# Three buffers instead of two for the split queries and keys, and loops over chunks written out

### What is the reference?

```python
x = x + _L0_attn_a_ref(_layernorm(x), w_qkv, w_proj)          # 16 heads of 8, causal, rope
x = x + _L0_ffn_ref(_layernorm(x), router_w, w1_all, w2_all)  # 8 experts, the top 2
x = x + _L0_attn_b_ref(_layernorm(x), wq, bq, wk, bk, wv, bv, wo, bo, rot_cos, rot_sin)
x = x + _L0_ffn_ref(_layernorm(x), router_w, w1_all, w2_all)
...
qkv = x @ w_qkv
q, k, v = jnp.split(qkv, 3, axis=-1)
q = q * cos + _rotate_half(q) * sin
k = k * cos + _rotate_half(k) * sin
att = jnp.einsum('bhtd,bhsd->bhts', q, k) * scale
```

### What does the change do?

The tile of split parts gets three buffers, and each buffer a store signal of its own, so that the chunk that waits for a buffer is three behind the one that stored from it, not two. Since a buffer's number is now the chunk's number modulo three, the loops over chunks are written out in full, in the projections and in the feed-forwards, which use the same helper.

```diff
+SPLITS = 3
...
 def chunks(engine, steps, ahead=1):
-    pairs = (CHUNKS - 1 - ahead) // 2
-    steps(0, 0)
-    with engine.Fori(0, pairs) as i:
-        for k in (1, 2):
-            steps(i, k)
-    for k in range(2 * pairs + 1, CHUNKS):
+    for k in range(CHUNKS):
         steps(0, k)
...
-                    src = parts[:, p, s, r * CHUNK:(r + 1) * CHUNK]
+                    src = parts[:, k % SPLITS, s, r * CHUNK:(r + 1) * CHUNK]
...
-                    sp.dma_start(dst, src).then_inc(stored[p], 16)
+                    sp.dma_start(dst, src).then_inc(stored[k % SPLITS], 16)
...
-            for p in range(2):
-                sp.sem_inc(stored[p], 16)
+            for signal in stored:
+                sp.sem_inc(signal, 16)
...
-                act.wait_ge(stored[p], i * STORES + (k // 2 * STORES + 16))
+                act.wait_ge(stored[k % SPLITS], k // SPLITS * STORES + 16)
                 for s in range(2):
                     act.wait_ge(full_ready, i * 4 + (2 * k + s + 1 + FULL_FROM))
-                    act.copy(parts[:, p, s, 0:CHUNK], full[:, p, s, :]).then_inc(part1, 1)
+                    act.copy(parts[:, k % SPLITS, s, 0:CHUNK], full[:, p, s, :]).then_inc(part1, 1)
...
-                    for p in range(2):
-                        sp.wait_ge(stored[p], STORES * (CHUNKS // 2) + 16)
+                    for n, signal in enumerate(stored):
+                        sp.wait_ge(signal, STORES * len(range(n, CHUNKS, SPLITS)) + 16)
...
-        parts = sb("qk_split", [P, 2, 2, PARTS * CHUNK], BF16)
+        parts = sb("qk_split", [P, SPLITS, 2, PARTS * CHUNK], BF16)
```

More of the change, by code:

```diff
@@ L304, in third_parts @@
                     pool.wait_ge(part2, i * 4 + (2 * k + s + 1))
-                    pool.tensor_tensor(parts[:, k % 2, s, 2 * CHUNK:3 * CHUNK], rest[:, k % 2, s, :],
-                                       parts[:, k % 2, s, CHUNK:2 * CHUNK], ALU.subtract).then_inc(part3, 1)
+                    pool.tensor_tensor(parts[:, k % SPLITS, s, 2 * CHUNK:3 * CHUNK], rest[:, k % 2, s, :],
+                                       parts[:, k % SPLITS, s, CHUNK:2 * CHUNK], ALU.subtract).then_inc(part3, 1)
             def steps(i, k):
@@ L337, in second_parts @@
                     act.wait_ge(rest1, i * 4 + (2 * k + s + 1))
-                    act.copy(parts[:, k % 2, s, CHUNK:2 * CHUNK], rest[:, k % 2, s, :]).then_inc(part2, 1)
+                    act.copy(parts[:, k % SPLITS, s, CHUNK:2 * CHUNK], rest[:, k % 2, s, :]).then_inc(part2, 1)
             for k in first_chunks:
@@ L387, in rests @@
                     dve.wait_ge(part1, i * 4 + (2 * k + s + 1))
-                    dve.tensor_tensor(rest[:, p, s, :], full[:, p, s, :], parts[:, p, s, 0:CHUNK],
+                    dve.tensor_tensor(rest[:, p, s, :], full[:, p, s, :], parts[:, k % SPLITS, s, 0:CHUNK],
                                       ALU.subtract).then_inc(rest1, 1)
@@ L1531, in layer @@
                    "iota": iota_sb[:, :].rearrange("p (u e) -> p u e", e=EXPERTS)}
-        parts = sb("qk_split", [P, 2, 2, PARTS * CHUNK], BF16)
+        parts = sb("qk_split", [P, SPLITS, 2, PARTS * CHUNK], BF16)
         def signals(name):
-            return ([sem(f"{name}_stored{p}") for p in range(2)], [sem(f"{name}_loaded{q}") for q in range(QUADS)])
+            return ([sem(f"{name}_stored{p}") for p in range(SPLITS)], [sem(f"{name}_loaded{q}") for q in range(QUADS)])
         def first_loads(qk, loaded, causal):
```

### What does the profiler show before the change?

One profiled execution on the slowest core, in us unless ns is written; L12 is line 12 of the kernel. 1 busy time (PEld: TensorE's weight loads), 2 busy tenths in 40 slices (PEclk: granted clock), 3 DMA queues, 4 the chain that ended last, 5 costly groups with the idle time before them and its releaser, 6 DMA issues. The chain is left out here.

```text
span 1624.3 us, 33833 instructions
## 1 busy us (share of the span) xinstructions
PE 1519.5 (94%) x11680; PEld 664.9 (41%) x11680; DVE 1357.3 (84%) x3342; ACT 1163.1 (72%) x2360; POOL 287.2 (18%) x545
## 2 busy tenths in 40 slices
PE   6689999999999899984999999999999999998998
PEld 3324444444444366752233333333333333334766
DVE  6788888888888268885999999999999999963787
ACT  4517777767767767754288887888788878886776
POOL 5712222222222211134002000000000000001110
PEclk9759999999999999987599999999999999998999
DMA  5431111211111000019441111111111111000000
GB/s 154 131 95 32 38 57 32 61 33 53 40 33 32 2 1 1 0 29 140 76 106 32 32 31 32 32 32 31 31 31 32 31 31 24 11 3 1 14 19 20
DMA packets 102278, 65.60 MB, mean 40 GB/s; under 512 B 63448, under 2 KB 87128, under 8 KB 102128
## 3 DMA queue, kind: packets, MB, share of 16 engines
q1 hardware_dynamic: 102128, 63.67, 17.7%
HBM read 46.06 MB, written 17.56 MB: 39 GB/s over the span
## 5 line engine op out<-in xcount | busy, mean ns | idle before, releaser
L1259 DVE TENSOR_REDUCE ab_maxima<-ab_psA 128x1 f32<-128x512 f32 x1024 | 632.6, 683 | 24.0 <-PE ab_psA L1314 20.5
L1217 ACT ACTIVATE ab_weights<-ab_psB 128x512 f32<-128x512 f32 x1024 | 528.4, 602 | 107.7 <-PE ab_psB L1365 107.5
L1217 ACT ACTIVATE aa_weights<-aa_psB 128x512 f32<-128x512 f32 (+1 forms) x640 | 303.3, 560 | 89.5 <-PE aa_psB L1365 89.1
L1365 PE MATMUL ab_psB<-Q,K 64*128 64x512 bf16 x2048 | 271.7, 377 | 0.1
L1387 PE MATMUL ab_psO<-ab_weights,ab_values 128*9 128x512 f32 x2048 | 267.8, 595 | 0.4 <-ACT ab_weights L1217 0.4
L1259 DVE TENSOR_REDUCE aa_maxima<-aa_psA 128x1 f32<-128x512 f32 (+2 forms) x384 | 226.3, 640 | 48.9 <-PE aa_psA L1314 47.8
L1314 PE MATMUL ab_psA<-K,Q 64*128 64x512 bf16 x1024 | 252.2, 396 | 14.8 <-DVE ab_maxima L1226 12.4
L1314 PEld LDWEIGHTS ab_psA<-K,Q 64*128 64x128 bf16 x1024 | 76.5, 93 | 277.0 <-DVE ab_maxima L1259 235.4
L1314 PE MATMUL aa_psA<-K,Q 64*128 64x512 bf16 (+3 forms) x768 | 181.4, 343 | 8.5 <-DVE aa_maxima L1259 1.3
L1365 PE MATMUL aa_psB<-Q,K 64*128 64x512 bf16 (+3 forms) x1536 | 171.4, 326 | 0.1
L1387 PE MATMUL aa_psO<-aa_weights,aa_values 128*9 128x512 f32 (+3 forms) x1536 | 154.3, 489 | 8.5 <-ACT aa_weights L1217 6.8
(11 more groups left out here) (155 smaller groups left out, 1537.4 us busy)
## 6 DMA issues: line engine op xcount, KB each, us to landing
Q<-q_parts_b SPq DMA_DIRECT2D x288, 32.0 KB
K<-k_parts_b SPq DMA_DIRECT2D x288, 32.0 KB
Q<-q_parts_a SPq DMA_DIRECT2D x64, 96.0 KB
K<-k_parts_a SPq DMA_DIRECT2D x64, 96.0 KB
q_parts_a<-qk_split SPq DMA_DIRECT2D x24, 128.0 KB, 2.4
k_parts_a<-qk_split SPq DMA_DIRECT2D x24, 128.0 KB, 2.4
q_parts_b<-qk_split SPq DMA_DIRECT2D x24, 128.0 KB, 2.8
k_parts_b<-qk_split SPq DMA_DIRECT2D x24, 128.0 KB, 3.3
```

What stands on the lines that cost most here:

```text
L1217: act.activation(weights[:, weight_slot(b, r, unit), 0:n], psB[:, at % SCORE_SLOTS, 0:n], ACT.Exp, scale=SCALE).then_inc(b_read, 1)
L1259: dve.tensor_reduce(maxima[:, s].rearrange("p (j t) h -> p j t h", t=KB)[:, j:j + pairs, qt, half:half + 1], bank[:, 0:pairs * n].rearrang ...
L1365: mm = pe.matmul(psB[:, slot, at:at + CHUNK - n0], span(K[q], n, e, x, P * kb, P), span(Q[q], n, e, x, CHUNK * h + n0, CHUNK - n0), start= ...
```

### How fast was the old version?

| what | value |
|---|---|
| time, median of 3 runs (lowest to highest) | 1621.99 us (1621.77 to 1622.64) |
| the profiled execution: its time, its span | 1626.04 us, 1624.3 us |
| instructions | 33833 |
| TensorE matmul busy | 1519.5 us (94%) |
| VectorE busy | 1357.3 us (84%) |
| ScalarE busy | 1163.1 us (72%) |
| GpSimd busy | 287.2 us (18%) |
| DMA, mean over the span | 40 GB/s |
| instruction fetches by DMA (two queues) | 1.41 MB and 0.52 MB |

### Faster or slower?

Run time stayed within half a per cent, down by 0.3%.

The changed kernel takes 1618.1 us, median of 9 runs (1614.8 to 1622.29), against 1621.77 us (1618.28 to 1623.96) for the kernel before: a ratio of 0.997, 95% interval 0.9959 to 0.9982. By the ratio that is 0.003 x 1621.77 = 4.9 us, by the interval 2.9 to 6.6 us; the plain medians lie 3.7 us apart. The forecast was 9 us.

The account below looks back on a forecast made before the run. The prediction took the two projections to be held up by their own buffers, with ScalarE waiting 31.3 us for stores. Gains of 5 + 3 + 1 = 9 us gave 1613 us, range 1606 to 1618.5 us.

Parts of the forecast that it names:

- The first term: First projection: a third buffer removes most of ScalarE's 14.5 us wait for stores, but next limits leave a 5 us gain.
- the pace of 6.3 us a chunk: First projection: estimated from nearly full VectorE and GpSimd; against about 7.5 us, five delayed chunks at 1.2 us give 6 us.
- The second term: Second projection: SyncE's issue becomes the limit, the block ending at the sixth chunk's stores (counted from zero), 3 us gained.
- the room: Second projection: SyncE waited 18.9 us, 15.3 before its first store, so only 3.6 us was left to win.
- The third term: Written-out loops spare register work and loop edges in projections and feed-forwards: 0.5 us each, 1 us in all.
- The feared cost of the longer straight code: Both feed-forwards: fetching code idles TensorE a further 5%, 12 us against 8 us won, giving 1626 us; slower had chance 0.04.

### Why was the prediction right in its direction and nearly twice too large?

**Main cause.** The kernel became 4.9 us faster (2.9 to 6.6), not 9. The third buffer takes away waits of ScalarE, but behind them SyncE's issuing was the next limit, and in the second projection it was the limit already. With the loops written out and two buffers only 1.1 us were gained, so most of the gain is the buffer's, and the traces place it in the first projection, by 2.2 to 2.4 us. ScalarE's wait for stores fell from 14.5 us to none in the first projection and from 16.8 to 5.4 us in the second. But a projection is left only when all engines have met, and the stores and early loads that SyncE issues one after the other now end last in both. In the second projection GpSimd is done with its last third parts at 755.28 us, 14.4 us earlier on the clock than before (5.2 us of them because the projection began earlier), and then waits 8.17 us for SyncE's last issue, where it had waited 0.33 us. Without the early loads of that projection the kernel took 1610.02 us, 8.9 us less than the changed kernel by their ratios; with the same number of loads of a sixteenth of the bytes it took 1619.57 us, nothing less. That shows that the issuing of these loads, and not the moving of their bytes, sets the end.

The measured 1618.1 us lies only 0.4 us inside the forecast range of 1606 to 1618.5 us, less than the runs differ among themselves. That the range held is luck in part: two of the three terms of the sum were at least twice too large.

**The first term, 5 us in the first projection.** The step that failed is the pace of 6.3 us a chunk, which was estimated from two engines that were nearly full. The pace is 7.1 us, and it could be read before the change: the third parts of the first two chunks, which no buffer held up, started 7.14 us apart. In the changed kernel those of the next chunks do too:

```profile
31.97 2.79 POOL L305 TENSOR_TENSOR qk_split<-pa_rest,qk_split 128x512 bf16<-128x512 f32 x2
39.11 2.28 POOL L305 TENSOR_TENSOR qk_split<-pa_rest,qk_split 128x512 bf16<-128x512 f32 x2
...
37.46 2.74 POOL L300 TENSOR_TENSOR qk_split<-pa_rest,qk_split 128x512 bf16<-128x512 f32 x2
44.56 2.79 POOL L300 TENSOR_TENSOR qk_split<-pa_rest,qk_split 128x512 bf16<-128x512 f32 x2
51.70 2.74 POOL L300 TENSOR_TENSOR qk_split<-pa_rest,qk_split 128x512 bf16<-128x512 f32 x2
```

The first two lines are from before, the others from after. ScalarE's first casts came about 7.5 us a chunk before; a pace of 7.1 leaves 0.4 us a chunk to win, about 2 us over five chunks. GpSimd's first work after the block starts at 79.61 us, not 83.63. Of these 4.0 us some 1.6 are gained before any buffer is short: the first of the small input loads held SyncE 6.04 us in that execution and 7.60 us in the profiled one before, and the first casts follow it, at 24.57 and 26.22 us. So the buffer brought about 2.4 us here; with the loops written out and two buffers the projection was as long as before, to 0.2 us. The pace holds the stores back until the fifth chunk; the later chunks come faster, but SyncE issues without a break from there (62.00 to 78.93 us) and GpSimd, done at 76.00 us, waits 3.61 us for it.

The reason for the slow pace is that VectorE and GpSimd slow each other when neither is kept idle by ScalarE. VectorE subtracts the first parts from the fp32 values (the rests), and GpSimd the second parts from the rests (the third parts). Rows of one small operation, VectorE's cast of the identity, show the slowing. Before, GpSimd was idle from 79.05 to 80.40 us:

```profile
80.13 0.21 DVE L1506 CAST ident_bf<-ident 128x128 bf16<-128x128 f32 x1
...
80.40 1.16 POOL L305 TENSOR_TENSOR qk_split<-pa_rest,qk_split 128x512 bf16<-128x512 f32 x1 [1.34 <-ACT qk_split L338]
```

After, GpSimd was at its last four third parts:

```profile
72.64 1.17 DVE L1501 CAST ident_bf<-ident 128x128 bf16<-128x128 f32 x1
...
70.56 5.44 POOL L300 TENSOR_TENSOR qk_split<-pa_rest,qk_split 128x512 bf16<-128x512 f32 x4
```

With the third parts cut to a quarter of their columns:

```profile
63.83 0.44 DVE L1503 CAST ident_bf<-ident 128x128 bf16<-128x128 f32 x1
```

The same cast took 0.21 us alone, 1.17 us beside GpSimd's full third parts and 0.44 us beside the narrow ones. VectorE's rests have a median of 1425 ns where it was 708; with the narrow third parts they fell to 806 ns, and the kernel took 1612.31 us, 6.2 us less than the changed kernel by the ratios. That run shortens GpSimd's own work too, so how much of the pace is the slowing alone stays open.

The Trainium skill, "SBUF — State Buffer", section "SBUF: two separate sides", says that VectorE and GpSimd share a pair of ports that one of them holds for a whole instruction while the other is blocked, among others when VectorE's operation has two inputs in SBUF and GpSimd's reads SBUF. The rests are such operations, and the trace agrees: 708 ns became 1425 ns. The cast has one input, and whether it meets the other condition that the Trainium skill names there, a two-port mode, no run here shows.

**The second term, 3 us in the second projection.** It was forecast that SyncE's issue would become the limit, and that the end would pass from GpSimd's third parts to SyncE's stores. The end did pass, but SyncE had been the limit before: its queue ran without a break for 33.9 us and ended 0.9 us ahead of GpSimd, and ScalarE's last wait, 5.83 us, was for stores that SyncE had issued 3.5 us after their third parts were ready. A third buffer does not shorten such a queue. The step that failed is the room: 3.6 us of SyncE's waiting after its first store were taken for time that could be won. They lie before the stores of the second and third chunks, 0.83 and 2.82 us. The third chunk's first casts did wait for a buffer before, 1.98 us, and no longer do; but the gaps are still there, 1.85 and 1.87 us. The first chunks' stores now begin 5.6 us apart (717.34, 722.95 and 728.57 us) and take 3.7 us, and so the queue runs dry at the engines' pace, whatever the number of buffers.

From the start of the projection's statistics to VectorE's first work in the attention it took 770.18 - 707.51 = 62.67 us before and 763.63 - 702.31 = 61.32 us after: 1.35 us won. The sum closes: SyncE came to the third chunk's stores 1.1 us sooner (26.26 instead of 27.34 us after the start), needed 0.6 us more for its unbroken stretch from there (34.5 instead of 33.9 us), and GpSimd no longer ends 0.9 us after it (769.67 against 768.73). But this is one pair of traces. With the loops written out and two buffers the same stretch took 61.70 us, and in the kernel with the narrow third parts, whose second projection is the changed kernel's, 59.61 us. So the runs do not show that the buffer won anything here.

**The third term, 1 us for the loops.** Right as far as the runs can tell: with the loops written out and two buffers the kernel took 1622.31 us against 1623.41 us, ratio 0.9993 (0.9984 to 1.0002), by the ratio 1.1 us, with no gain at all inside the interval. The feared cost of the longer straight code did not come: TensorE was busy 120.37 of 124 us in the feed-forward, before 120.12.

**The two traces together.** Their spans differ by 6.7 us, more than the 4.9 us by the ratio; the profiled execution before took 1626.04 us, 4.3 us more than the median of its kernel. About 1.6 us come from the input loads, 2.4 us from the rest of the first projection, 1.2 us from its end to the second projection (623.71 before, 622.54 us after) and 1.35 us from the second projection; from there to the end it is 854.12 and 853.97 us. It stays open whether the shorter input loads belong to the change; the traces of the four other kernels with the loops written out had 5.45 to 5.99 us at this load, but there is only one trace of the kernel before. The 1.2 us are no sign of the change either: in the kernel with two buffers and the loops written out that stretch took 619.67 us.

### What carries over to other kernels?

When an engine waits for a buffer's stores, look first when these stores were issued. If the queue came to them late, as in the second projection here, the wait is the queue's, and a further buffer lets the engines run ahead but leaves the end where it is. If the queue was itself waiting for the data, as before most stores of the first projection, the buffer can help, up to the next limit. So add up the issue times of the queue that serves the buffers, and see whether its gaps lie where the buffer can close them.

When a pace is to be estimated from two engines that are nearly full at the same time, read it from the starts of one operation in chunks that no buffer holds up; here that gave 7.1 us, and the estimate was 6.3. The next step in this kernel would be fewer or cheaper issues on SyncE before the block's end; a kernel that leaves the 36 early loads out altogether was 8.9 us faster, but moving them elsewhere was not tried.

### What did the runs show of the hardware?

Issuing was dearer than expected. An early load held SyncE's queue for about 0.30 us whether it carried all its 32 KB or a sixteenth, and the six stores of a chunk held it about 3.7 us, some 0.6 us each, while one store took 2.7 us from issue to landing (the median). The Trainium skill, "DMA: Bandwidth & Descriptors", section "Issuing engines are not separate DMA queues", says that the time to initiate a DMA is usually small relative to the DMA itself. For one store here it is about a fifth of the time to landing; but the next store is issued before the last has landed, and the issues on one queue follow each other, so in the second projection it is their sum, 34.5 us without a break, that the block waits for.

The other surprise is the size of the slowing between VectorE and GpSimd: a cast of 128 x 128 elements took more than five times as long beside GpSimd's subtractions, 1.17 us for 0.21.
